# Graph network on one core: the attention's product of rows and exponentials in two halves around another group's additions

**Profile.** The page is one execution under the profiler, slowest core; times in us unless marked ns, Lnnn a source line. Parts: engine busy times, 40 slices in busy tenths (PEclk is TensorE's granted clock), DMA queues, the critical chain, the costliest instruction groups (busy, mean ns, idle before and its releaser), DMA issues. The chain is left out here.

```text
span 6984.3 us, 125037 instructions
## 1 busy us (share of the span) xinstructions
PE 5249.7 (75%) x43071; PEld 4733.0 (68%) x43072; DVE 4077.3 (58%) x8551; ACT 1922.8 (28%) x3180; POOL 4412.3 (63%) x4309
## 2 busy tenths in 40 slices
PE   1555655565565699999799998878888888888886
PEld 1555555555455598989689897667777777777773
DVE  5555655555565577777777777334444444444444
ACT  1444444444444533333433333000000000000000
POOL 3677777777777255555255553077777777777740
PEclk8777777777777799999999999556777767676765
DMA  7666666666666377777577775133333333333311
GB/s 169 213 230 235 216 232 233 223 230 227 233 219 212 139 262 265 261 268 256 182 266 258 272 257 190 48 82 81 80 81 80 80 80 80 78 82 80 80 45 34
DMA packets 672349, 1194.06 MB, mean 171 GB/s; under 512 B 215765, under 2 KB 469459, under 8 KB 658855
## 3 DMA queue, kind: packets, MB, share of 16 engines
q1 hardware_dynamic: 444626, 836.53, 34.5%
q0 software_dynamic: 137216, 285.72, 14.2%
q10 hardware_dynamic: 90324, 69.76, 3.2%
HBM read 920.20 MB, written 271.41 MB: 171 GB/s over the span
## 5 line engine op out<-in xcount | busy, mean ns | idle before, releaser
L759 POOL DMA_INDIRECT work<-table,idx x1584 | 1526.5, 964 | 1133.2 <-DVE idx L880 473.8
L1559 POOL DMA_INDIRECT work<-table,idx x1616 | 1683.7, 1042 | 720.3 <-issue 513.8
L1093 PE MATMUL wps<-work 128*128 128x136 f32 x10404 | 1624.7, 302 | 206.6 <-ACT work L951 192.7
L848 DVE TENSOR_TENSOR work<-nps,ring 128x544 f32<-128x544 f32 (+1 forms) x1326 | 941.6, 710 | 1126.5 <-PE wps L1093 1068.2
L1093 PEld LDWEIGHTS wps<-work 128*128 128x128 f32 x10404 | 1394.4, 202 | 278.4 <-ACT work L951 228.5
L749 POOL DMA_INDIRECT slots_d<-xden x1088 | 1184.4, 1089 | 368.8 <-issue 323.8
L951 ACT ACTIVATE work<-work 128x512 f32<-128x512 f32 (+1 forms) x1326 | 822.0, 620 | 1627.3 <-DVE work L852 1550.1
L852 DVE TENSOR_TENSOR work<-nps,ring 128x512 f32<-128x512 f32 (+1 forms) x1326 | 895.8, 676 | 53.0 <-PE nps L1082 50.4
L1643 DVE TENSOR_TENSOR ring<-nps,work 128x1024 f32<-128x1024 f32 x202 | 247.3, 1224 | 987.3 <-DMA work<-table,idx 987.0
L1581 PE MATMUL nps<-we,work 128*128 128x256 f32 x1616 | 683.3, 518 | 136.6 <-ACT work L1780 136.6
L1082 PE MATMUL nps<-zall,xden 128*128 128x128 bf16 (+1 forms) x10404 | 727.3, 219 | 11.5 <-DVE zall L893 11.5
(11 more groups left out here) (265 smaller groups left out, 5794.3 us busy)
## 6 DMA issues: line engine op xcount, KB each, us to landing
ring<-slots_d SPq DMA_DIRECT2D x102, 3315.0 KB, 12.8
work<-in_edge_attr SPq DMA_DIRECT2D x195, 512.0 KB
xden<-in_edge_attr SPq DMA_DIRECT2D x136, 512.0 KB
slots_d<-xden SPq DMA_DIRECT2D x68, 994.5 KB
onehot_d<-work ACTq DMA_DIRECT2D x408, 128.0 KB
work<-in_edge_attr SPq DMA_DIRECT2D x201, 256.0 KB, 2.8
work<-table,idx POOLq DMA_INDIRECT x3200
slots_d<-xden SPq DMA_DIRECT2D x68, 663.0 KB
```

The costliest lines, as they stand in the source:

```text
L759: nc.gpsimd.indirect_dma_start(gx[:, s, j * D:(j + 1) * D], None, table, bass.IndirectOffsetOnAxis(ap=idx[:, s, j:j + 1], axis=0),).then_i ...
L848: nc.vector.tensor_tensor(edst[:, i, 0:n, :], iotap.unsqueeze(1).to_broadcast([P, n, SW]), slotted[:, par, q * QT:q * QT + n, D:D + 1].to_ ...
L1093: last = nc.tensor.matmul(wps[par][:, 0:SW], emsg[:, i, t * D:(t + 1) * D], edst[:, i, t, :], start=(q == 0 and t == 0), stop=(q == QUADS ...
L1559: nc.gpsimd.indirect_dma_start(gx[:, s, j * DH:(j + 1) * DH], None, table2, bass.IndirectOffsetOnAxis(ap=idx[:, s, j:j + 1], axis=0)).then ...
```

**Starting point.**

| | before |
|---|---|
| time, median of 3 (lowest to highest) | 6982.89 us (6980.98 to 6983.9) |
| the profiled execution: its time, its span | 6986.11 us, 6984.3 us |
| granted TensorE clock, mean of the span | 0.797 |
| busy: PE, PEld, DVE | 75%, 68%, 58% |
| busy: ACT, POOL | 28%, 63% |

**Task.**

```python
x = concatenate([nfeats[src], efeats], axis=1)            # 128 + 64 features an edge
x_proj = (x @ W_proj_w.T + W_proj_b).reshape(-1, H, D)     # 4 heads of 32
e = sum(x_proj * attn_vec, axis=-1)
emax = segment_max(e, dst, num_segments=N)
ex = exp(e - emax[dst])
denom = segment_sum(ex, dst, num_segments=N)
alpha = ex / denom[dst]
m = (x_proj * alpha[:, :, None]).reshape(-1, H * D)
h_neigh = segment_sum(m, dst, num_segments=N)
h = relu((h_neigh + nfeats) @ W_out_w.T + W_out_b)         # then a layer norm
```

**Patch.** VectorE makes `msg` in two instructions of 512 elements a partition. The first stands where the whole product stood; the second stands behind the additions of the group before (and behind the correction by `facp` and `fac` in a chunk's first group). Each half raises the semaphore `s_m3`; TensorE waits for the first half ahead of its first four sums and for the second ahead of the fifth.

```diff
--- before.py
+++ after.py
@@ -1609,9 +1609,11 @@
                 def sum_step(b, m, q):
                     s, n = q % 2, count(b, q)
                     pe.wait_ge(s_h3[s], n + 1)
-                    pe.wait_ge(s_m3[s], n + 1)
+                    pe.wait_ge(s_m3[s], n * 2 + 1)
                     pe.wait_ge(s_a3[s], n + 1)
                     for j in range(J):
+                        if j == J // 2:
+                            pe.wait_ge(s_m3[s], n * 2 + 2)
                         nc.tensor.matmul(wps[s][:, 0:WIN], msg[:, s, j * D:(j + 1) * D], hot[:, s, j, :],
                                          start=(j == 0), stop=(j == J - 1))
                     for j in range(J):
@@ -1745,13 +1747,18 @@
                         hot[:, s, :, :], win[:, :].unsqueeze(1).to_broadcast([P, J, WIN]),
                         dloc[:, bass.ds((b * K + q) * J, J)].unsqueeze(2).to_broadcast([P, J, WIN]),
                         ALU.is_equal).then_inc(s_h3[s], 1)
+
+                    def weighted(half):
+                        lo, hi = half * GE // 2, (half + 1) * GE // 2
+                        nc.vector.tensor_tensor(
+                            msg[:, s, lo:hi].rearrange("p (q d) -> p q d", d=HD),
+                            ring_rows(m, q)[:, lo:hi].rearrange("p (q d) -> p q d", d=HD),
+                            exc[:, m, q * J * H + lo // HD:q * J * H + hi // HD].unsqueeze(2).to_broadcast(
+                                [P, J * H // 2, HD]),
+                            ALU.mult).then_inc(s_m3[s], 1)
+
                     v.wait_ge(s_exc, (b + 1) * 16)
-                    nc.vector.tensor_tensor(
-                        msg[:, s, :].rearrange("p (q d) -> p q d", d=HD),
-                        ring_rows(m, q).rearrange("p (q d) -> p q d", d=HD),
-                        exc[:, m, q * J * H:(q + 1) * J * H].unsqueeze(2).to_broadcast([P, J * H, HD]),
-                        ALU.mult).then_inc(s_m3[s], 1)
-
+                    weighted(0)
                     if q in (1, 2) and not (isinstance(b, int) and b == B):
                         v.wait_ge(s_sc, (b + 1) * 4 + 2 * q)
                     if q > 0:
@@ -1767,6 +1774,7 @@
                         nc.vector.tensor_tensor(den[:, bass.ds(first, 1)], den[:, bass.ds(first, 1)],
                                                 fac[:, :], ALU.mult).then_inc(s_f3, 1)
                         v.wait_ge(s_f3, b)
+                    weighted(1)
 
                 by_chunks(v, rows_step, between_step, sum_step, after_step, ahead=False)
                 add_window(B, R - 1)
```

**Effect.** Faster: a run takes 0.91% less time than it did.

| | before | after |
|---|---|---|
| time, median of 4 (lowest to highest) | 6981.93 us (6980.34 to 6983.9) | 6917.98 us (6914.89 to 6921.09) |
| ratio, 95% interval | | 0.9909 (0.9893 to 0.9925) |
| span of the profiled execution | 6984.3 us | 6919.3 us |
| busy: POOL | 4412.3 us | 4344.1 us |
| busy: DVE | 4077.3 us | 4094.7 us |

A forecast was written before the change was run, and what follows sets the result against it. The prediction took GpSimd's gather issues to bound the edge loop; 100 us given back by halving the product, 30 us back where additions wait, and TensorE taking part of the rest, made 70 us: 6913 us, range 6865 to 6975.

The forecast's parts named there:

- GpSimd bounds the loop: Attention's edge loop: a group takes 10.95 us, of which plain issues need 10.0 and one stretched issue the other 0.85.
- The first half stretches an issue by about 0.35 us: Product's first half in VectorE: smaller stretch gives back about 0.5 us a group, 100 us over 202 groups.
- Where the additions wait for TensorE, the second half meets an issue: Product's second half: meets an issue about every second time, some 0.15 us a group, 30 us back.
- TensorE takes part of the rest: Edge loop: TensorE, busy 501 of 600 us at clock 0.72, takes part of the gain; no separate size.
- its 70 us: Whole kernel: the gain the prediction took as the sum of its terms, giving 6913 us.
- TensorE's limit: Edge loop: below about 10.3 us a group TensorE would be the bound.
- The earlier start of the sums is worth little: TensorE's sums: they waited for the product only 54.2 us in all, so starting earlier gains little.
- The strongest way to the other side: Second half behind TensorE's turn: TensorE loses 0.2 us a group, both halves stretch an issue; 7020 us; slower 0.08.

**Why the prediction was right: the bound, the price of the product, and the steps that missed.**

The main cause of the 64 us is that the product is two instructions instead of one. GpSimd's gather issues bound the edge loop, eight for each group of 1024 edges. An issue that starts while VectorE works on a product with both inputs in SBUF ends only about 0.8 us after the instruction does, where it would take 0.95 us. A product of 1.22 us stretched it by 0.84 us in the mean, halves of 0.68 us by 0.31 to 0.37, quarters of 0.42 by 0.14. The time followed the gathers' busy time in every kernel in which GpSimd hardly waited for indices. In the table, "at once" is pieces of the product right behind each other, with nothing between them; "early sums" means that TensorE starts on the first half, "late sums" that it waits for both:

| kernel | gathers busy, against 1683.7 us before | time against before |
|---|---|---|
| the change | -64.9 us | -64 us |
| halves at once, early sums | -85.9 us | -82 us |
| halves at once, late sums | -82.4 us | -75 us |
| quarters at once | -106.1 us | -108 us |
| whole product, second factor from PSUM | -125.2 us | -127 us |

The last line is a kernel whose whole product stands where it stood and reads its second factor from PSUM, and which leaves the exponentials out of the sums. It shows that it is the product's second input from SBUF: same length (1.22 us), same place, and no issue stretched by it. The Trainium skill, SBUF — State Buffer, section "Who interferes with whom", states that a VectorE instruction with two SBUF inputs contends with a GpSimd instruction that reads SBUF. These runs agree (the kernel keeps the indices of the gathers in SBUF), with 1.81 us for an issue inside the product of the kernel before and 0.95 us inside the one that reads PSUM.

Step by step, as the prediction had them:

- GpSimd bounds the loop, at 10.0 us of plain issues a group and 0.85 us of stretch. The bound is right: taking the product's stretch away gave 127 us. The stretch was too large: 0.84 us is what a stretched issue loses, but the product stretched 153 issues in 202 groups, 0.64 us a group. The rest of the 10.95 us a group is smaller stretches and idle time somewhat above 0.30 us between issues.
- The first half stretches an issue by about 0.35 us where the whole product did by 0.85. Right: 0.31 us measured. The term was counted for all 202 groups, 100 us, and that was too much; the traces give 128.4 - 41.8 = 87 us, since only 153 of the products stretched an issue. The comparison ahead of the product stretched 38 (11.3 us before and after), and that stayed.
- Where the additions wait for TensorE, the second half meets an issue, and 30 us are given back. Right: 72 issues, 23.6 us. The prediction did not name a second way to the same cost: in a chunk's first group the correction stands between the halves too, and 22 of the 50 second halves right behind it stretched an issue. With both halves right behind each other the stretches by the product fall from 65.4 to 42.3 us.
- TensorE takes part of the rest. No part of it is seen: the stretches fell by 128.4 - 41.8 - 23.6 = 63 us (about 60 with the issues that start just ahead of a half), the gathers' busy time by 64.9 and the time by 64. The prediction gave this term no size: its 70 us are 100 less 30. With the product's stretch gone altogether the loop went down to 10.3 us a group, just where the prediction put TensorE's limit; whether TensorE holds it below that, no run shows. That the sum came within 6 us of the measured gain is in part luck, as both of its terms were too large, by 13 and by 6 us, and they have opposite signs.
- The earlier start of the sums is worth little, since they had waited for the product only 54.2 us. This step missed. It took a wait of the kernel before for the price in the kernel after. The move puts the second half behind VectorE's wait for a turn of TensorE, a small transpose that TensorE makes just ahead of its sums. The change without its early start, the halves still around the additions, took 1.0027 of the time before where the change takes 0.9909, some 82 us more. In its profiled execution TensorE stood idle for 179 us in all between its turns and its sums (28 us in the change), and GpSimd waited 132.8 us for indices (4.9 before). The early start fills that gap with the sums of the first half. The granted clock was lower in that execution too, 0.65 in a stretch where the change has 0.73, and what each of the two costs is not parted. With both halves right behind each other the early start is worth nothing that can be measured: 0.9887 with it, 0.9892 without.
- The strongest way to the other side was 7020 us: the second half, behind TensorE's turn, delays TensorE, and both halves stretch an issue. The delay is real. Without the early start the kernel took 7010 us, though its gathers were busy 61.4 us less than before; in the change the early start keeps most of the delay away.

So of the three parts the split gains 75 us, the move costs (26 us with the whole product, about 94 with halves and late sums, 1.0027 against 0.9892), and the early start takes back nearly all that the move costs. The split without the other two measured 0.9892 and the change 0.9909. Their intervals overlap, so the times do not settle whether the change as a whole loses something against the split alone. The stretches point that way (48.0 us by products with the split alone, 65.4 in the change).

The kernel with moved halves and late sums spreads widely (6978 to 7041 us). Its slower executions had the lower clock: the six with a mean granted clock of 0.789 or less took 7005 to 7041 us, the four above that 6978 to 7015 us. Which of the two brings the other stays open.

**What to carry to other kernels.**

When GpSimd's DMA issues bound a loop, look for issues that take longer than the others and for what VectorE does when they start. Here a VectorE instruction with two SBUF inputs cost a stretched issue 0.84 us of its 1.22, though VectorE was busy only 290 of 600 us. Reading one input from PSUM removed the cost, and cutting the instruction into pieces right behind each other reduced it. Do not move a part of a producer behind a wait for the engine that consumes it. The change then needed an early start of the consumer to repair this, and without that early start it lost 82 us, more than the 64 that it brings.

**What the runs showed of the hardware.**

- VectorE's instructions that followed each other without a gap did not hold GpSimd as one. An issue under two halves of 1.28 us together took 1.32 us, and an issue under a whole product of 1.22 us took 1.81 us.
- An issue was stretched when it started inside the product or a very short time ahead of it. In the timeline of the change's kernel (start us, us) one half begins 0.06 us after an issue, and the issue takes 1.56 us; another begins 0.10 us after an issue, and neither is longer than it is alone:

```profile
...
6008.25 1.56 POOL L1559 DMA_INDIRECT work<-table,idx  x1 [0.30 <-issue]
6008.31 0.67 DVE L1753 TENSOR_TENSOR work<-ring,zall 128x512 f32<-128x512 f32 x1
...
6524.10 0.95 POOL L1559 DMA_INDIRECT work<-table,idx  x1 [0.30 <-issue]
...
6524.20 0.67 DVE L1753 TENSOR_TENSOR work<-ring,zall 128x512 f32<-128x512 f32 x1
...
```

  The latest such start ahead of a product was 0.08 us, in the kernel with the whole product moved; it has twelve of them. The Trainium skill, SBUF — State Buffer, section "SBUF: two separate sides", states that whichever of the two starts first keeps the shared port for its whole instruction and the other one waits. For VectorE first the trace agrees, with 1.28 us for 0.95. For the issue first it does not: both halves after their issues took their plain 0.67 us, and at 6008.25 it was the issue that waited. The measurement decides.
- Additions with one input in PSUM and one in SBUF (the rows, 1.23 us) stretched no issue: the 84 issues of the change's kernel that start in the first 0.9 us of one took 0.95 us at most.
